# Twelve expert tiles taken between the last chunk's steps, from an early table

## What was changed

A small table is made from the counts after twelve chunks. It lists the first twelve tiles whose 128 rows are all there by then. These tiles run as extra steps of the chunk pipeline, from slot 264 on and 2.4 slots apart; a tile's own slots shrink to 0.6 of a chunk slot. Their loads wait until the last chunk has read `u`. The final table subtracts the tiles taken and lists 60. The early tiles use the PSUM banks `ps_0` and `ps_d[2]` for the hidden layer and `ps_d[3]` for the output.

```diff
+EARLY = 12
+EARLY_CHUNKS = 12
+EARLY_AT = 264
+EARLY_STEP = 2.4
+NT2 = NT - EARLY
...
+def early_tiles(tile_steps):
+    return [(EARLY_AT + t * EARLY_STEP + slot * EARLY_STEP / TILE_SLOTS, step) for t in range(EARLY)
+            for slot, step in tile_steps(Item(t, t, RING, 0))]
...
-        tile_w = sb("tile_w", [P, 5, NT])
+        tile_w = sb("tile_w", [P, 5, NT2])
...
-        y_banks = (ps_o, ps_x, ps_d[3])
+        y_banks = (ps_o, ps_x, ps_1)
+        hid_banks = (ps_0, ps_d[2])
         def y_bank(t):
-            return y_banks[t.q // 2 % 3]
+            return ps_d[3] if is_early(t) else y_banks[t.q // 2 % 3]
...
+            e.wait_ge(early_ready, 1)
+            starts = load_ring(e, early_start, 0, E * REGION - P)
+            e.wait_ge(sent[0], 16 * J * EARLY_CHUNKS // 2)
+            e.wait_ge(sent[1], 16 * J * EARLY_CHUNKS // 2)
+            e.wait_ge(n_summed, NK * NCH)
+            for t in range(EARLY):
+                e.dma_start(xs[:, t, :], rows[bass.ds(starts[t], P), :]).then_inc(xs_here[t], 16)
+
             e.wait_ge(table_ready, 1)
             e.wait_ge(sent[0], 16 * J * NCH // 2)
             e.wait_ge(sent[1], 16 * J * NCH // 2)
...
# ScalarE
+            def tile_steps(t):
+                return [(-3, lambda: turned(t)), (2, lambda: gelu(t))]
+            pipeline(e, chunk_steps, once=once + early_tiles(tile_steps), **CHUNKS)
+            pipeline(e, tile_steps, **TILES)
...
# TensorE
                 def second():
                     e.wait_ge(hid_ready, t.n + 1)
-                    if t.has(6):
+                    if is_early(t):
+                        if t.has(2):
+                            e.wait_ge(v_y, t.n - 1 - t.q % 2)
+                    else:
                         e.wait_ge(v_y, t.n - 5 - t.q % 2)
...
                 return [(-4, turn), (0, first), (5, second)]
+            pipeline(e, chunk_steps, once=placed(TENSOR_ONCE, ...) + early_tiles(tile_steps), **CHUNKS)
             pipeline(e, tile_steps, **TILES)
...
# VectorE
                 return [(-13, fetch), (6.8, finish_1), (7, finish_2), (7.2, finish_3)]
+            pipeline(e, chunk_steps, once=once + [(EARLY_CHUNKS * SLOTS + 30, early_table),
+                                                  (EARLY_CHUNKS * SLOTS + 44, early_load),
+                                                  (NCH * SLOTS + 28.6, table)] + early_tiles(tile_steps), **CHUNKS)
+            e.wait_ge(table_ready, 1)
             pipeline(e, tile_steps, before=before, **TILES)
...
# GpSimd
+            def tile_steps(t):
+                return [(10, lambda: store(t))]
+            pipeline(e, chunk_steps, once=early_tiles(tile_steps), **CHUNKS)
+            pipeline(e, tile_steps, **TILES)
```

More of the change, by code:

```diff
@@ L43 @@
 ROUND = float(1 << 23)
+ROUND_ANY = 1.5 * (1 << 23)
 NO_TOKEN = 1 << 20
@@ L128, in placed, with pipeline @@
     return found
-def pipeline(engine, steps_of, total, slots, ring, loop_from, rounds, turns, before=None, once=()):
+def early_tiles(tile_steps):
+    return [(EARLY_AT + t * EARLY_STEP + slot * EARLY_STEP / TILE_SLOTS, step) for t in range(EARLY)
+            for slot, step in tile_steps(Item(t, t, RING, 0))]
+def pipeline(engine, steps_of, total, slots, ring, loop_from, rounds, turns, first=0, before=None, once=()):
     def turn(item):
@@ L141, in turn @@
             other = item.at(-k)
-            if item.static() and not 0 <= other.n < total:
+            if item.static() and not first <= other.n < total:
                 continue
@@ L271, in build @@
         cum = sb("cum", [P, E])
-        tile_w = sb("tile_w", [P, 5, NT])
-        tile_expert = sb("tile_expert", [P, NT], I32)
-        tile_start = sb("tile_start", [P, NT], I32)
+        tile_w = sb("tile_w", [P, 5, NT2])
+        tile_expert = sb("tile_expert", [P, NT2], I32)
+        tile_start = sb("tile_start", [P, NT2], I32)
+        early_expert = sb("early_expert", [P, EARLY], I32)
+        early_start = sb("early_start", [P, EARLY], I32)
+        early_past = sb("early_past", [P, 2, EARLY, E - 1])
+        early_w = sb("early_w", [P, 2, EARLY])
+        early_n = sb("early_n", [P, E])
         room = u[:, :, :, :].rearrange("p k q c -> p (k q c)")
@@ L287, in in_u @@
             return v.rearrange(f"p ({' '.join(names)}) -> p {' '.join(names)}", **dict(zip(names, shape)))
-        past = in_u(2, NT, E - 1)
-        taken[0] = 0
         xs = in_u(RING, ROW)
@@ L296, in build @@
         ws = x_in[:, :, :].rearrange("p c t -> p (c t)")[:, 0:WRING * WC].rearrange("p (q f) -> p q f", q=WRING)
-        assert WRING * WC <= NCH * J * D and RING % WRING == 0 and WRING % 2 == 0 and F == FC * D
+        past = x_in[:, :, :].rearrange("p c t -> p (c t)")[:, WRING * WC:WRING * WC + 2 * NT2 * (E - 1)]\
+            .rearrange("p (a t x) -> p a t x", a=2, t=NT2)
+        assert WRING * WC + 2 * NT2 * (E - 1) <= NCH * J * D and RING % WRING == 0 and WRING % 2 == 0 and F == FC * D
         setup_room = row[:, :, :, :].rearrange("p q j r -> p (q j r)")
@@ L390, in build @@
         table_ready = sem("table_ready")
+        early_ready = sem("early_ready")
         xs_here = [sem(f"xs_here{i}") for i in range(RING)]
@@ L409, in build @@
         CHUNKS = dict(total=NCH, slots=SLOTS, ring=2, loop_from=3, rounds=5, turns=(-3, NCH + 4))
-        TILES = dict(total=NT, slots=TILE_SLOTS, ring=RING, loop_from=8, rounds=(NT - 9) // RING,
-                     turns=(-4, NT + 4))
+        TILES = dict(total=NT, slots=TILE_SLOTS, ring=RING, first=EARLY, loop_from=EARLY + 8,
+                     rounds=(NT2 - 9) // RING, turns=(EARLY - 4, NT + 4))
         assert 3 + 5 * 2 <= NCH - 3 and NT % RING == 0
@@ L417, in build, with is_early @@
         N_W = 13
-        y_banks = (ps_o, ps_x, ps_d[3])
+        y_banks = (ps_o, ps_x, ps_1)
+        hid_banks = (ps_0, ps_d[2])
         def y_bank(t):
-            return y_banks[t.q // 2 % 3]
+            return ps_d[3] if is_early(t) else y_banks[t.q // 2 % 3]
+        def is_early(t):
+            return t.static() and t.n < EARLY
         def load_ring(e, table, at, limit):
@@ L428, in load_ring, with picker @@
             return values
-        def picker(e, table, shift, ahead, limit):
+        def picker(e, table, ahead, limit):
             now = []
             def before(i):
-                now[:] = load_ring(e, table, i * RING + (TILES["loop_from"] + ahead + shift), limit)
+                now[:] = load_ring(e, table, i * RING + (TILES["loop_from"] + ahead - EARLY), limit)
             def pick(t):
                 if t.static():
-                    return e.value_load(table[0:1, t.n + shift:t.n + shift + 1], min_val=0, max_val=limit)
+                    return e.value_load(table[0:1, t.n - EARLY:t.n - EARLY + 1], min_val=0, max_val=limit)
                 return now[(t.q - TILES["loop_from"] - ahead) % RING]
@@ L493, in _ @@
             e.wait_ge(pad_sent, 16 * E)
-            before, start_of = picker(e, tile_start, 0, 4, E * REGION - P)
+            before, start_of = picker(e, tile_start, 4, E * REGION - P)
             def tile_load(t):
                 start = start_of(t)
-                if t.has(RING):
-                    e.wait_ge(stored[t.q], 16 * t.round)
+                e.wait_ge(stored[t.q], 16 * t.round)
                 e.dma_start(xs[:, t.q, :], rows[bass.ds(start, P), :]).then_inc(xs_here[t.q], 16)
@@ L629, in _ @@
                 ln1_exp=[lambda g=g: ln1_exp(g) for g in range(len(LN1))])
-            pipeline(e, chunk_steps, once=once, **CHUNKS)
             def turned(t):
@@ L642, in gelu @@
                 for f in range(FC):
-                    ins = e.activation(hid[:, t.q % 2, f, :], (ps_0, ps_1)[t.q % 2][:, f * P:(f + 1) * P], ACT.Gelu,
+                    ins = e.activation(hid[:, t.q % 2, f, :], hid_banks[t.q % 2][:, f * P:(f + 1) * P], ACT.Gelu,
                                        bias=ws[:, t.q % WRING, B1 + f:B1 + f + 1])
                 ins.then_inc(hid_ready, 1)
-            pipeline(e, lambda t: [(-3, lambda: turned(t)), (2, lambda: gelu(t))], **TILES)
+            def tile_steps(t):
+                return [(-3, lambda: turned(t)), (2, lambda: gelu(t))]
+            pipeline(e, chunk_steps, once=once + early_tiles(tile_steps), **CHUNKS)
+            pipeline(e, tile_steps, **TILES)
         @block.tensor
@@ L801, in chunk_steps @@
                     ranks=ranks, turn_o=turn_o)
-            pipeline(e, chunk_steps, once=placed(TENSOR_ONCE, columns=columns,
-                                                 gate_rows=[lambda h=h: gate_rows(h) for h in range(2)]), **CHUNKS)
             def tile_steps(t):
@@ L818, in first @@
                     for f in range(FC):
-                        ins = e.matmul((ps_0, ps_1)[t.q % 2][:, f * P:(f + 1) * P],
+                        ins = e.matmul(hid_banks[t.q % 2][:, f * P:(f + 1) * P],
                                        ws[:, t.q % WRING, f * P:(f + 1) * P], xst[:, t.q % 2, :], start=True, stop=True)
@@ L833, in tile_steps @@
```

(69 more changed lines are left out.)

## The computation

```python
# x: (8, 1024, 128) f32; 8 experts; F = 512
h = _layernorm(x) * (1 + ca) + sa
x = x + ga * attn(h, ...)            # state-space layer: exp of (delta * A), N = 16 states
h = _layernorm(x) * (1 + cb) + sb
logits = h @ Wr + br
idx = argmax(logits); gates = softmax(logits)[idx]
for ei in range(8):
    y = gelu(h @ W1[ei] + b1[ei]) @ W2[ei] + b2[ei]
    out += y * (gates * (idx == ei))[:, None]
x = x + gb * out
```

## The kernel as it stood

| | value |
|---|---|
| median of three runs | 700.37 us |
| the profiled execution, its own time | 699.58 us |
| its span | 697.8 us |
| PE busy | 565.9 us (81%) |
| DVE busy | 509.0 us (73%) |
| ACT busy | 497.7 us (71%) |
| POOL busy | 445.8 us (64%) |
| matmul records of a tile's stage, 580 to 680 us | 20.0 us busy in every 20 us |
| first transpose of a tile | starts at 544.38 us |

### Its profile

One profiled execution on the slowest core, in us unless ns is written; L12 is line 12 of the kernel. 1 busy time (PEld: TensorE's weight loads), 2 busy tenths in 40 slices (PEclk: granted clock), 3 DMA queues, 4 the chain that ended last, 5 costly groups with the idle time before them and its releaser, 6 DMA issues.

```text
span 697.8 us, 12569 instructions
## 1 busy us (share of the span) xinstructions
PE 565.9 (81%) x3476; PEld 339.8 (49%) x3476; DVE 509.0 (73%) x1375; ACT 497.7 (71%) x997; POOL 445.8 (64%) x268
## 2 busy tenths in 40 slices
PE   1756778898898998998998989858562799999992
PEld 1312323544434434444344344333222799999992
DVE  2465698888888888888888888785946366776671
ACT  1236788888989989889889899874620566666661
POOL 0001756687978979878878879795744055755573
PEclk9867999899999999999999999996865799999996
DMA  8920000010100101101101101001012535454530
GB/s 272 368 55 1 0 1 0 1 46 1 47 35 11 45 0 45 45 0 45 45 0 45 42 3 46 12 34 46 0 46 91 140 101 161 124 147 130 145 109 4
DMA packets 26205, 43.49 MB, mean 62 GB/s; under 512 B 5676, under 2 KB 17711, under 8 KB 26176
## 3 DMA queue, kind: packets, MB, share of 16 engines
q1 hardware_dynamic: 19776, 26.32, 12.8%
q0 software_dynamic: 6400, 16.82, 6.7%
HBM read 24.74 MB, written 18.91 MB: 63 GB/s over the span
## 4 chain that ended last, share of the span: by engine, by line
PE 57%; DVE 19%; ACT 9%; issue 9%; DMA 2%; POOL 1%; SPq 1%; DVEq 0%; ACTq 0%; POOLq 0%
PE ps L819 9%; DVE u L1002 7%; PE ps_d L738 6%; PE ps_o L746 5%; ACT u L583 4%; PE ps_o L829 3%; PE ps_x L829 3%; PE ps_d L829 3%; DVE row L1111 3%; PE ps L727 3%; PE ps L697 3%; PE ps L683 3%; PE ps_o L716 2%; PE ps L702 2%; PE ps L698 2%
## 5 line engine op out<-in xcount | busy, mean ns | idle before, releaser
L1233 POOL TENSOR_TENSOR u<-u,crep 128x1024 f32<-128x1024 f32 x128 | 299.8, 2365 | 147.0 <-ACT u L590 146.7
L1002 DVE SCALAR_TENSOR_TENSOR u<-ps_d,a_pos,u 128x512 f32<-128x512 f32 x256 | 181.5, 743 | 30.2 <-ACT u L583 28.3
L583 ACT ACTIVATE u<-ps_d,a_neg 128x512 f32<-128x512 f32 x256 | 161.7, 689 | 14.7 <-PE ps_d L738 11.0
L590 ACT ACTIVATE u<-u 128x1024 f32<-128x1024 f32 x128 | 133.7, 1059 | 20.0 <-DVE u L1002 20.0
L1253 POOL DMA_INDIRECT out_dram<-u x72 | 82.2, 1142 | 68.7 <-DVE u L1216 49.8
L643 ACT ACTIVATE u<-ps,x_in 128x128 f32<-128x128 f32 x288 | 82.1, 368 | 41.9 <-PE ps L819 41.8
L738 PE MATMUL ps_d<-delta,consts 32*128 32x512 f32 x512 | 80.8, 703 | 26.6 <-DVE u L1002 26.6
L1244 POOL DMA_INDIRECT rows<-row,slot x64 | 63.6, 994 | 28.1 <-issue 15.7
L727 PE MATMUL ps<-consts 128*128 128x256 f32 x224 | 65.0, 436 | 19.4 <-DVE th L958 19.4
L819 PE MATMUL ps<-u,x_in 128*128 128x128 f32 x576 | 77.9, 279 | 0.0
L819 PEld LDWEIGHTS ps<-u,x_in 128*128 128x128 f32 x576 | 71.7, 196 | 0.1
(11 more groups left out here) (169 smaller groups left out, 967.7 us busy)
## 6 DMA issues: line engine op xcount, KB each, us to landing
u<-rows SPq DMA_DIRECT2D x72, 192.5 KB, 2.5
ffn<-ffn_W_dram SPq DMA_DIRECT2D x2, 2048.0 KB, 20.2
x_in<-x_dram SPq DMA_DIRECT2D x1, 3584.0 KB, 13.8
rows<-pad SPq DMA_DIRECT2D x8, 192.5 KB, 4.7
out_dram<-u POOLq DMA_INDIRECT x72, 2.5
rows<-row,slot POOLq DMA_INDIRECT x64, 2.7
consts<-consts_dram SPq DMA_DIRECT2D x1, 760.0 KB, 4.7
x_in<-x_dram SPq DMA_DIRECT2D x2, 256.0 KB, 3.2
```

Of the source, the lines that this page charges most:

```text
L583: e.activation(u[:, k, qd, :], ps_d[i % NQ][:, :], ACT.Exp, scale=a_neg[:, NK * qd + k:NK * qd + k + 1]).then_inc(e_ready, 1)
L590: e.activation(two, two, ACT.Exp, scale=-1.0, bias=1.0).then_inc(g_ready, 1)
L1002: e.scalar_tensor_tensor(out=u[:, k, qd, :], in0=ps_d[i % NQ][:, :], scalar=a_pos[:, g:g + 1], in1=u[:, k, qd, :], op0=ALU.mult, op1=ALU.a ...
L1233: e.tensor_tensor(u[:, k, q0:q1, :], u[:, k, q0:q1, :], crep[:, c.q, :].unsqueeze(1).broadcast_to([P, q1 - q0, CH]), ALU.mult)\
```

## A guess before measuring

The prediction took TensorE to bound the tile stage from 600 us on. A send delayed by 26 us against 22.6 us saved ends the kernel some 3 to 4 us later: 704 us, range 694 to 712.

## On the chip

The edit cost 2.0% of the run time.

| | before | after |
|---|---|---|
| median | 699.72 us (4 runs) | 713.77 us (4 runs) |
| lowest to highest | 696.45 to 702.88 | 710.56 to 717.09 |
| ratio after / before | | 1.0202, 95% interval 1.0128 to 1.0275 |
| the profiled execution, its own time | 699.58 us | 715.89 us |
| its span | 697.8 us | 714.1 us |

The change makes the kernel slower by 14 us. The windows of the profile after, which answer to the earlier trace rows, have the same columns: length, then busy us (instructions) of PE, PEld, DVE, ACT and POOL, then granted clock, DMA share and GB/s.

A forecast was written before the change was run, and what follows sets the result against it.

The forecast's parts named there:

- The twelve tiles: Tile stage on TensorE: a tile costs 1.88 us, so twelve tiles moved away save 22.7 us, also given as 22.6.
- From the last send to the first transpose: Wait between the last chunk's send and the first transpose of the tiles behind it: claimed to stay 10.8 us.
- The send: Last chunk's send in GpSimd's in-order queue, behind the last early store: claimed at about 560 us, against 533.63 before.
- the end of the last logits: Loads and early tiles give 533 us without stalls; ScalarE table changes and waits add an estimated 8, giving 541.
- ranks and table: Step from the last logits to the finished final table: claimed to take 8 us.
- the last four early tiles: Early tiles left to run behind the final table, ahead of the last send: claimed to take 6 us.
- finish and stores: Finish of the last four early tiles and their stores, ahead of the last send: claimed to take 4 us.
- The start, 515 us: Time when the last chunk has read `u` and the early loads can start: claimed at 515 us.
- The way to the other side: Fuller TensorE keeps its clock at 1.0 and waits hide behind tile work: send at 551 us, kernel 695 us.

## Afterwards

### Why the prediction was wrong in its size

The prediction was 704 us, 694 to 712, and the direction was right: slower. Its mechanism was that the last chunk's send stands in GpSimd's in-order queue behind the store of the last early tile, that this tile stands behind the final table, and that the delay of the send outweighs the twelve tiles saved. The kernel took 713.77 us, 14 above the kernel before, outside the range. Path and direction came as said: VectorE ends the final table at 562.40 us, TensorE goes on with the ninth early tile's second matmuls at 562.87, released by VectorE's first operation behind the table, and the send leaves behind the stores of the last two early tiles. What failed is the time of that send.

The main cause of the measured time is that queue order. In the changed kernel the last chunk's slots are ready at 556.9 us and its send is issued at 574.75, behind the stores of tiles 10 and 11; TensorE then stands still for 15.7 us, from 569.2 to 584.9. With the early stores alone put behind the sends the kernel took 702.24 us, 1.0006 of the kernel before (0.998 to 1.0031), where the change as made gives 1.0202 (1.0128 to 1.0275). The second cause is the small table of the first twelve chunks and its reads into registers, about 5 us.

Point by point:

- The twelve tiles were said to save 22.6 us. From the first transpose behind the last send to the end of the span it is 129.2 us (584.92 to 714.1) instead of 153.4 (544.38 to 697.8): 24.2 us saved. Right within 1.6 us. (The working is loose in the last digit: 181 records in 20.00 us and 17 records a tile make 22.5, and it is given once as 22.7 and once as 22.6.)
- From the last send to the first transpose of the tiles behind it was said to stay 10.8 us; it is 10.2. Right.
- The send was said to come at about 560 us; it came at 574.75. This is the step that failed. Its sum was 515 us for the last chunk's last read of `u`, 26 to the end of the last logits, 8 for ranks and table, 6 for the last four early tiles, and 4 for their finish and stores, 559 in all. Every term was too small, by 6.8, 4.5, 2.0, 0.8 and 1.6 us:
  - The start, 515 us, took the chunks as untouched. They ended 6.8 us later. 1.0 of it is there long before the small table and is a difference between two executions. The prediction left out what the small table and its reads into registers cost VectorE in the dense part of the kernel. With the table and the reads alone added to the kernel before, it took 5.0 us more (ratio 1.0071, 1.0044 to 1.0098). This is a missing term rather than a mis-sized one, and the largest of the misses.
  - 26 us from there to the end of the last logits; it is 30.5. Three function table loads of ScalarE and not two fell ahead of the second normalisation's result, since Ln and Exp each brought one (five more in all, where four were said). The send of chunk 13, which the last chunk's rows wait for, landed 5.2 us after its last issue instead of 3.3, with the twelve early loads under way. And TensorE's granted clock over this stretch was 0.78 in the mean, while the 1.88 us that a tile costs were read from a stretch at 1.00. What each of the three is worth was measured for the loads alone: with five of them taken out this stretch took 27.5 us.
  - For ranks and table it is 10.0 us and not 8 (552.4 to 562.4), for the last four early tiles 6.8 and not 6. Finish and stores were put at 4 us; it is 5.6, as a store's issue took up to 1.37 us and two stand between the last finish and the send.
- The way to the other side was a TensorE that stays at full clock with the waits hidden behind tiles. It did not come about: the clock was 0.84, 0.67, 0.77 and 0.74 in the four windows from 520 to 560 us, where it had been 0.50, 0.50, 0.50 and 0.97: better while the hole was filled, and 1.00 in none of them.

The sum closes: 41.1 us later for the send, 0.6 less to the first transpose, 24.2 saved, 16.3 of span, and the spans differ by 16.3.

Two other explanations fell. Switches between ScalarE's function tables are not the main cost: with Identity in place of Gelu in the early tiles, which takes out five of the six loads, the kernel still took 713.44 us (1.0150 of the kernel before, 1.0114 to 1.0186), and its tail, from the last read of `u` to the last matmul, shortened by 1.7 us only. And the delay of the last chunk's steps by tiles ahead of them is real but nearly free: with the stores behind the sends and all early tiles moved behind the last chunk's steps, the send came at 541.1 us instead of 560.0 and the kernel took 702.70 us instead of 702.24.

What the two together would give, the stores behind the sends and no cost for the small table, was not run. The two measured effects, 5.0 us for the table and a tail that is 4.0 us shorter than before with the stores behind the sends, suggest a kernel some 4 us faster than before; that is argued, not shown.

### What to carry to other kernels

Before moving work into an idle stretch, write down for every in-order queue what now stands ahead of the step that releases the next stage. Here most of a hole in TensorE was filled, and one of 15.7 us was opened by a send that stood behind the stores of the early tiles, on an engine that had idled for 21.6 us just before the first of them. A release like the last send goes ahead of everything that nobody waits for. And the bookkeeping that makes early work possible has a price in the stage where it runs: 5 us of small VectorE steps and register reads in a stage where VectorE is busy some 25 of 30 us took a fifth of what twelve tiles could save.

### What the runs showed of the hardware

A switch to another function set costs ScalarE 1.3 us here: the activation before it ends at 531.66 us, the load starts at 531.67 and lasts 1.28, and the next activation starts at 532.97. The Trainium skill, "ScalarE: Activation LUTs", section "What ACT_TABLE_LOAD costs", gives about 1283 ns for the load and 1380 ns more for a drain; the trace agrees with the first and shows no drain. The same page, section "Table sets: the hidden batching unit", lists Ln followed by Exp as one load, since one set has both. In this trace they took two, at 531.67 and 533.29 us, once Gelu had stood between them and the set loaded at the kernel's start. In the kernel before, whose only loads start at 0.72 and 546.48 us, the same Ln and Exp ran at 521.91 and 522.24 us without one.

One VectorE multiply of 128x84 elements for the small table took 2.25 us (446.10 to 448.35) where a step of equal size ahead of it took 0.24. A GpSimd multiply ran from 445.86 to 448.24 us. With the small table and its reads alone added to the kernel before, that same multiply took 0.23 us, and another step of the table, which met a GpSimd multiply there (448.87 to 451.29), took 1.92. The Trainium skill, "SBUF — State Buffer", section "Who interferes with whom", says that a VectorE instruction with two SBUF inputs contends with a GpSimd instruction that reads SBUF, and calls contention for their shared port pair an exclusive lock. The traces agree: both slow steps have two SBUF inputs, and they end within 0.11 and 0.03 us of GpSimd's multiply. So some 2 of the 5.1 us of the small table are this wait.
